# Routing beside the token loop, lists of slots by scatters to DRAM, and gathers ahead of scatters

### Which function is being tuned?

```python
h = tok(x)                                            # (64, 63, 512)
h = h + attn(layernorm(h))                            # 3 heads, softmax over keys, mean over heads, fc
xf = layernorm(h)
scores = softmax(xf @ gate_w)                         # 8 experts
sel = top_k(scores + expert_bias, 2)                  # 2 experts for a token
routed_in = xf[token_idx] * top_scores_sorted[:, None]   # rows sorted by expert
hh = silu(ragged_dot(routed_in, w1, counts)) * ragged_dot(routed_in, w3, counts)
out = (silu(xf @ sw1) * (xf @ sw3)) @ sw2             # shared expert, hidden size 448
out = out.at[token_idx].add(ragged_dot(hh, w2, counts))
return h + out
```

### What does the change do?

Routing of a group of four tiles is spread by VectorE over the token tiles of the next group (functions that run in the tile's steps as `in_hole`, `in_gap` and `in_pow`); ranks come from two small TensorE products for each group, with a running count for each expert in `cum`. Every expert has a region of its own in two DRAM lists, and GpSimd scatters (token number + 1, score) there, one indirect DMA for each tile and each of the two choices; a scatter to a list waits until the one before it has landed. The last tile makes a batch of its own. After the loop the rows of the lists that are in use are gathered, added and transposed. The lists are filled with zeros at the start. The weights of experts 0 and 1 are loaded during tiles 16 to 23, not after the loop. The last block's low part moves from GpSimd to VectorE. In the routed stage `y_sb` has two buffers, and GpSimd issues one more gather ahead of a scatter. The loop bodies on the engines now hold four tiles (on SyncE the loop is unrolled).

```diff
+            EARLY = TILES // 2
+            for i in range(TILES - 3):
...
+                if EARLY <= i < EARLY + 2 * KT:
+                    if i == EARLY:
+                        sp.wait_ge(s_cut, 16 * 2 * KT)
+                    load_block((i - EARLY) // KT, (i - EARLY) % KT)
 
             last = (TILES - 1) * P
...
+            def list_out(b, n, tiles, ahead=0):
+
+                pool.wait_ge(r_where, b + 1)
+                for t in tiles:
+                    for k in range(TOPK):
+                        pool.wait_ge(s_list[k], 16 * (LIST_ROWS // P) + 16 * (GROUP * b + ahead + t))
+                        pool.sem_inc(s_issue, 1)
+                        pool.indirect_dma_start(out=slots_dram[k][:, :],
+                                                out_offset=bass.IndirectOffsetOnAxis(ap=where[n][:, t, k:k + 1], axis=0),
+                                                in_=entry[n][:, t, k, :], in_offset=None).then_inc(s_list[k], 16)
+
+            def token_tile(i, attend, ffn, more=True, listing=None):
 
                 a, f = i + 1, i
                 if attend:
...
                     nc.gpsimd.tensor_tensor(rstd[:], varsum[:], neg_half[:], ALU.pow).then_inc(T["t_rstd"], 1)
                 if not ffn:
                     routing_constants()
+                if listing is not None:
...
+            def group(g, listed, before):
+                token_tile(g * GROUP, True, True, listing=(g - 2, 0, range(2, 4)) if before else None)
+                token_tile(g * GROUP + 1, True, True)
+                token_tile(g * GROUP + 2, True, True)
...
+            token_tile(i, True, True, listing=(LAST_GROUP - 2, 0, range(2, 4)))
+            token_tile(i + 1, True, True)
+            token_tile(i + 2, True, True, more=False, listing=(LAST_GROUP - 1, 1, range(0, 2)))
+            list_out(LAST_GROUP - 1, 1, range(2, 4))
+            list_out(LAST_GROUP, 2, range(GROUP - 1))
+            list_out(GROUPS, 3, range(1), ahead=-1)
+
+
+            pool.wait_ge(r_row, 1)
+            for k, to in enumerate((listed, listed_too)):
+                pool.wait_ge(s_list[k], 16 * (LIST_ROWS // P + TILES))
+                pool.indirect_dma_start(out=to[0:SLOT_TILES, :], out_offset=None, in_=slot_rows[k][:, :],
+                                        in_offset=bass.IndirectOffsetOnAxis(ap=row_idx[0:SLOT_TILES, 0:1], axis=0)
+                                        ).then_inc(s_listed, 16)
...
 
             def gather(t, c, first=False):
                 j = 2 * t + c
-                if not first:
+                if first:
+                    rows = slot_idx[:, j:j + 1]
+                else:
                     pool.wait_ge(R["e_xps"], j - 1)
...
-            def scatter(j, first=False):
+            def scatter(t, c, first=False):
+                j = 2 * t + c
...
                 pool.wait_ge(R["e_ysb"], j + 1)
+                if not (first and c == 0):
+                    pool.wait_ge(s_scatter, 16 * j)
                 pool.sem_inc(s_issue, 1)
-                pool.indirect_dma_start(out=out[:, :], out_offset=bass.IndirectOffsetOnAxis(ap=s_idx[:, 0:1], axis=0),
-                                        in_=y_sb[:], in_offset=None, compute_op=ALU.add).then_inc(s_scatter, 16)
+                pool.indirect_dma_start(out=out[:, :],
+                                        out_offset=bass.IndirectOffsetOnAxis(ap=s_idx[c][:, 0:1], axis=0),
+                                        in_=y_sb[c][:], in_offset=None, compute_op=ALU.add).then_inc(s_scatter, 16)
...
+            def slot_pair(t, first=False):
+                gather(t, 0)
+                scores(t - 1, 1)
+                scatter(t - 2, 0, first)
+                gather(t, 1)
+                scores(t, 0)
+                scatter(t - 2, 1, first)
...
+            with pool.Fori(3, SLOT_TILES // 2) as t:
+                slot_pair(t)
...
+            def exponentials(b, tiles=GROUP):
+                act_e.wait_ge(r_ez, b + 1)
+                A(z[:, 0:tiles], z[:, 0:tiles], ACT.Exp).then_inc(r_exp, 1)
+
...
+            def route_shift(b, f, tiles=GROUP):
+
+                dve.wait_ge(T["t_lg"], f + 1)
+                shifted(b, V.reduce_max(rmx[:, 0:tiles], lg[:, 0:tiles], axis=AX.X))
+                V.tensor_tensor(z[:, 0:tiles], lg[:, 0:tiles], over_e(rmx, tiles), ALU.subtract).then_inc(r_ez, 1)
+
+            def route_probabilities(b, tiles=GROUP):
+
+                dve.wait_ge(r_exp, b + 1)
+                normed(b, 1, V.reduce_sum(rsum[:, 0:tiles], z[:, 0:tiles], axis=AX.X))
+                normed(b, 2, V.reciprocal(rsum[:, 0:tiles], rsum[:, 0:tiles]))
+                normed(b, 3, V.tensor_tensor(prob[:, 0:tiles], z[:, 0:tiles], over_e(rsum, tiles), ALU.mult))
                 dve.wait_ge(s_bias, 16)
+                normed(b, 4, V.tensor_tensor(choice[:, 0:tiles], prob[:, 0:tiles],
+                                                 bias_bc.unsqueeze(1).broadcast_to([P, tiles, EXPERTS]), ALU.add))
+                square = [P, tiles, EXPERTS, EXPERTS]
+                normed(b, 5, V.tensor_tensor(ge[:, 0:tiles], choice[:, 0:tiles].unsqueeze(2).broadcast_to(square),
+                                                 choice[:, 0:tiles].unsqueeze(3).broadcast_to(square), ALU.is_ge))
+
+            def route_mask(b, tiles=GROUP):
+
+                square = [P, tiles, EXPERTS, EXPERTS]
+                masked(b, V.tensor_tensor(ge[:, 0:tiles], ge[:, 0:tiles],
+                                          before_e.unsqueeze(1).broadcast_to(square), ALU.mult))
+
+            def route_order(b, tiles=GROUP):
+
+                V.reduce_sum(ra[:, 0:tiles], ge[:, 0:tiles], axis=AX.X)
+                ordered(b, 1, V.reduce_sum(rb[:, 0:tiles], ge[:, 0:tiles].rearrange("p t e f -> p t f e"), axis=AX.X))
+                ordered(b, 2, V.tensor_tensor(ra[:, 0:tiles], ra[:, 0:tiles], rb[:, 0:tiles], ALU.subtract))
+
+            def route_choices(b, tiles=GROUP):
+
+                pair = [P, TOPK, tiles, EXPERTS]
+                chosen_by(b, 1, V.tensor_tensor(oh[:, :, 0:tiles], ra[:, 0:tiles].unsqueeze(1).broadcast_to(pair),
+                                                wanted.unsqueeze(2).broadcast_to(pair), ALU.is_equal))
+                chosen_by(b, 2, V.tensor_tensor(M[:, 0:tiles], oh[:, 0, 0:tiles], oh[:, 1, 0:tiles], ALU.add))
+                V.reduce_sum(S_e[:], M[:, 0:tiles].rearrange("p t e -> p e t"), axis=AX.X).then_inc(r_M, 1)
+
+            def route_counts(b, tiles=GROUP):
+
+                for t in range(1, tiles):
+                    summed(b, t, V.tensor_tensor(cum[:, t, :], cum[:, t - 1, :], M[:, t - 1, :], ALU.add))
+
+            def route_places(b, n, tiles=GROUP, at=0):
+
+                pair = [P, TOPK, tiles, EXPERTS]
+                dve.wait_ge(r_rank, b + 1)
+                place_by = bank[at][:, RANK:RANK + EXPERTS].unsqueeze(1).broadcast_to([P, tiles, EXPERTS])
+                placed_by(b, 1, V.tensor_tensor(pos[:, 0:tiles], cum[:, 0:tiles], place_by, ALU.add))
+                placed_by(b, 2, V.tensor_tensor(cum[:, 0, :], cum[:, 0, :],
+                                                bank[at][:, RANK + EXPERTS:RANK + 2 * EXPERTS], ALU.add))
+                placed_by(b, 3, V.tensor_tensor(tmp[:, :, 0:tiles], oh[:, :, 0:tiles],
+                                                pos[:, 0:tiles].unsqueeze(1).broadcast_to(pair), ALU.mult))
+                placed_by(b, 4, V.reduce_sum(pk[:, :, 0:tiles], tmp[:, :, 0:tiles], axis=AX.X))
+                if n == 0:
+                    for k in range(TOPK):
+                        dve.wait_ge(s_list[k], 16 * (LIST_ROWS // P) + 16 * GROUP * b)
+                V.tensor_scalar(where[n].rearrange("p t k -> p k t"), pk[:, :, 0:tiles], mask[:, 0:1], dump_at[:, 0:1],
+                                ALU.mult, ALU.add)
+
+            def route_entries(b, n, tiles=GROUP):
+
+                pair = [P, TOPK, tiles, EXPERTS]
+                placed_by(b, 5, V.tensor_tensor(tmp[:, :, 0:tiles], oh[:, :, 0:tiles],
+                                                prob[:, 0:tiles].unsqueeze(1).broadcast_to(pair), ALU.mult))
+                ins = V.reduce_sum(entry[n][:, :, :, 1].rearrange("p t k -> p k t"), tmp[:, :, 0:tiles], axis=AX.X)
+                if n == 0:
+                    ins = V.tensor_scalar(entry[n][:, :, :, 0], entry[n][:, :, :, 0], float(GROUP * P), None, ALU.add)
+                ins.then_inc(r_where, 1)
+
+            def token_tile(i, attend, ffn, before=True, first=False, last=False, u=0, in_hole=None, in_gap=None, in_pow=None):
...
                     V.scalar_tensor_tensor(out=act[:, 0:HID], in0=bank[6][:, 0:HID], scalar=0.5, in1=gate_t[:],
                                            op0=ALU.mult, op1=ALU.mult).then_inc(T["t_act"], 1)
                 if last:
-                    routing_probabilities()
+                    route_places(LAST_GROUP, 2, GROUP - 1)
+                    route_entries(LAST_GROUP, 2, GROUP - 1)
```

(193 more changed lines are left out.)

349 lines of the change are left out of this document (161 added, 188 removed).

### Where does the old version spend its time?

The page is one execution under the profiler, slowest core; times in us unless marked ns, Lnnn a source line. Parts: engine busy times, 40 slices in busy tenths (PEclk is TensorE's granted clock), DMA queues, the critical chain, the costliest instruction groups (busy, mean ns, idle before and its releaser), DMA issues.

```text
span 1219.9 us, 22494 instructions
## 1 busy us (share of the span) xinstructions
PE 1147.4 (94%) x6538; PEld 986.3 (81%) x6539; DVE 576.9 (47%) x1453; ACT 373.8 (31%) x940; POOL 392.9 (32%) x533
## 2 busy tenths in 40 slices
PE   8999999999999999975799999999889999999865
PEld 7868888888888888855688888888778888888754
DVE  0356666666666666679333333333223333333312
ACT  2234444444444444424221221221111221221201
POOL 1132322223333232323243343343233443343321
PEclk9999999999999999997899999999989999999978
DMA  9315555555555555549883333334943333333782
GB/s 339 138 62 199 188 194 192 195 183 181 181 181 181 194 196 195 189 171 347 253 244 60 69 60 61 69 61 90 354 90 66 69 58 62 69 60 60 218 246 27
DMA packets 51975, 184.59 MB, mean 151 GB/s; under 512 B 6900, under 2 KB 11508, under 8 KB 44150
## 3 DMA queue, kind: packets, MB, share of 16 engines
q1 hardware_dynamic: 36086, 147.13, 35.0%
q0 software_dynamic: 15872, 37.24, 16.7%
HBM read 102.52 MB, written 81.79 MB: 151 GB/s over the span
## 4 chain that ended last, share of the span: by engine, by line
PE 84%; DMA 8%; DVE 4%; issue 2%; SPq 1%; POOL 1%; ACT 0%; DVEq 0%; POOLq 0%; ACTq 0%
PE bank L1098 16%; PE bank L1099 15%; PE bank L1102 15%; PE bank L1116 11%; PE bank L1120 5%; DMA ring<-expert_parts 3%; PE bank L1108 3%; PE bank L1065 3%; DMA rows_out<-acc,s_idx 3%; PE bank L1262 2%; PE bank L1151 2%; PE bank L1121 2%; PE bank L1117 2%; PE bank L1196 2%; DMA h<-xn_rows,g_idx 2%; PE bank L1145 2%
## 5 line engine op out<-in xcount | busy, mean ns | idle before, releaser
L1098 PE MATMUL bank<-ring,xnT_hl 128*128 x560 | 213.2, 381 | 14.3 <-DMA ring<-expert_parts 11.9
L1099 PE MATMUL bank<-ring,xnT_hl 128*128 x560 | 205.2, 366 | 0.0
L539 POOL DMA_INDIRECT rows_out<-acc,s_idx x70 | 112.3, 1604 | 215.8 <-DVE acc L1005 215.8
L474 POOL TENSOR_TENSOR blk_hl<-cutting,blk_hl 128x1408 fp32r<-128x1408 f32 x32 | 103.0, 3218 | 208.5 <-ACT blk_hl L634 208.5
L692 ACT ACTIVATE hT_hl<-bank 128x512 fp32r<-128x512 f32 x70 | 42.0, 600 | 360.8 <-PE bank L1109 360.8
L1102 PE MATMUL bank<-ring,xnT_hl 128*128 x560 | 136.6, 366 | 0.0
L1014 DVE TENSOR_TENSOR hT_hl<-bank,hT_hl 128x512 fp32r<-128x512 f32 x70 | 48.4, 691 | 182.2 <-ACT hT_hl L692 182.2
L1098 PEld LDWEIGHTS bank<-ring,xnT_hl 128*128 128x128 f32 x560 | 106.8, 191 | 26.3 <-issue 17.4
L1116 PE MATMUL bank<-ring,hT_hl 128*128 x420 | 117.4, 416 | 2.1 <-issue 1.3
L1099 PEld LDWEIGHTS bank<-ring,xnT_hl 128*128 128x128 f32 x560 | 106.8, 191 | 8.6
L1102 PEld LDWEIGHTS bank<-ring,xnT_hl 128*128 128x128 f32 x560 | 106.3, 190 | 7.2
(11 more groups left out here) (242 smaller groups left out, 2182.9 us busy)
## 6 DMA issues: line engine op xcount, KB each, us to landing
expert_parts<-blk_hl SPq DMA_DIRECT2D x32, 1408.0 KB, 5.8
ring<-expert_parts SPq DMA_DIRECT2D x24, 1408.0 KB, 8.8
cutting<-in_wpack SPq DMA_DIRECT2D x32, 704.0 KB, 7.5
xn_rows<-xn SPq DMA_DIRECT2D x32, 256.0 KB, 5.2
rows_out<-acc SPq DMA_DIRECT2D x32, 256.0 KB, 4.3
ring<-expert_parts SPq DMA_DIRECT2D x8, 704.0 KB, 8.0
ring<-expert_parts SPq DMA_DIRECT2D x16, 224.0 KB, 8.6
fold<-in_WqT SPq DMA_DIRECT2D x3, 1024.0 KB, 8.9
```

The lines of the kernel that those rows point to most:

```text
L474: nc.gpsimd.tensor_tensor(blk_hl[:, 1, :], blk_raw, part(blk_hl, 0), ALU.subtract).then_inc(c_lo, 1)
L539: pool.indirect_dma_start(out=out[:, :], out_offset=bass.IndirectOffsetOnAxis(ap=s_idx[:, 0:1], axis=0), in_=y_sb[:], in_offset=None, comp ...
L1098: MM(dst, x[0], w[0], start=start and n == 0, stop=False)
L1099: MM(dst, x[0], w[1], start=False, stop=False)
```

### What were the times without the change?

| | |
|---|---|
| time of the runs | 1221.49 us (1217.22 to 1223.75) |
| profiled execution's own time, and its span | 1221.6 us, 1219.9 us |
| busy PE, PEld, DVE, ACT, POOL | 1147.4, 986.3, 576.9, 373.8, 392.9 us |
| PE busy and granted clock, 85 to 480 us (token loop) | 395.00 of 395.00 us, 1.00 |
| PE busy and granted clock, 540 to 550, 550 to 560 us | 4.73 us at 0.74, 0.00 us at 0.50 |
| PE busy and granted clock, 580 to 590, 590 to 600 us | 4.38 us at 0.78, 8.34 us at 0.70 |
| PE busy and granted clock, 900 to 950 us (routed stage) | 50.00 of 50.00 us, 1.00 |
| PE busy and granted clock, 870 to 900 us | 25.27 of 30.00 us, 0.89 |
| PE busy and granted clock, 1160 to 1180 us | 11.98 of 20.00 us, 0.84 |
| PE busy and granted clock, 1200 to 1220 us | 6.37 of 20.00 us, 0.76 |

### Faster or slower?

Change in run time: +0.37%.

The changed kernel took 1226.54 us (median of 20 runs, 1221.82 to 1231.66) beside 1221.87 us for the kernel before (20 runs, 1217.22 to 1225.43): ratio 1.0037, 95% interval 1.0023 to 1.005. It is a little slower, where 1198 us were forecast. The profiled execution took 1221.88 us and is among the fastest of its kernel, so the trace shows some 5 us less than the median.

A forecast was written before the change was run, and what follows sets the result against it. The prediction took TensorE to bound the token loop and most of the routed stage, with a serial stretch between; 1221 - 19 + 4 - 8 = 1198 us, 1184 to 1214 us 8 times in 10.

The forecast's parts named there:

- 4 us had been allowed: Token loop and before it: two small products a group, more constants and weight loads in tiles 16 to 23 cost about 4 us.
- The step that failed: Token loop, GpSimd: four list scatters about fill its 6.44 us idle before the split, with 1.75 us to spare.
- The forecast's own way to the slower side: Token loop: late list scatters push GpSimd past 1.75 us, each tile loses 1 us or more; 1228 us, chance of slower 0.05.
- VectorE's new steps: Token loop: the added routing steps fit VectorE's holes, such as one of 1.45 us.
- The change of stages: Last logits to first gather: most work moves into the loop, 30 of 49 us stay, about 19 us saved.
- The routed stage: Routed stage: gathers further ahead and a second result buffer give back some 8 us, with the clock.
- The early weight loads: Token loop, tiles 16 to 23: weight loads counted as a cost, within about 4 us shared with products and constants.
- The small terms: Loop and before it: rank products, constants and early weight loads together cost about 4 us.

### Why was the prediction wrong?

**The main cause.** 1198 us were forecast and 1226.54 us measured, because the token loop became 32 us longer, where 4 us had been allowed. GpSimd writes the lists in its in-order queue, and in two tiles of each group of four it has two token tiles to list. The second tile's scatters wait until the first tile's have landed (3.2 to 7.3 us in the loop), and the split of the expert weights and the power that the next tile's rows need stand behind them. With the lists split in four, so that the same 64 scatters are issued without that wait, the kernel took 1196.74 us (ratio to before 0.9789, 0.9749 to 0.9829). With the scatters of the first 26 tiles left out it took 1196.46 us. So the wait costs nearly all that was lost. That the time without it is the one that was forecast is partly luck: with four lists the loop was still 6.5 us longer than before and its start 4.9 us later, and the routed stage gained 15 us where 8 were forecast.

**The step that failed.** The prediction set four scatters against GpSimd's 6.44 us of idle time before the split, with 1.75 us to spare, and found that they about fill it. As issue time that was right: with four lists they take 4.9 us and the split still waits 1.26 us for ScalarE. The wait for the landing between the two pairs of scatters was left out of the sum, though the prediction used 3.7 us for a landing at the change of stages, and there as a serial cost. Four issues and one wait make 7.8 us at best (183.11 to 190.95 us in the first list tile) and 12.1 us at worst (453.75 to 465.87 us). The forecast's own way to the slower side came near this, GpSimd late past its 1.75 us in two tiles of four because scatters land late beside the loop's transfers; but even the shortest wait, 3.22 us, was enough. That this rival's 1228 us lies near the 1226.54 us measured is partly luck too: 32 us more in the loop and 19 us less at the change of stages, which it names, make 1234 us. Slower was given a chance of 0.05.

**A second way for the delay, not foreseen.** VectorE's new steps were taken to fit their holes at their usual length. But a subtraction on 32 elements a partition, 0.22 us in the median when it was moved to a later point of the tile, took 1.90 to 3.53 us when GpSimd's split ran beside it, and ended with the split. The kernel before shows such a case too, behind its loop: a product on 256 elements took 1.58 us while the split ran, its neighbours of that size 0.42 us.

```profile
536.94 3.28 POOL L474 TENSOR_TENSOR blk_hl<-cutting,blk_hl 128x1408 fp32r<-128x1408 f32 x1 [6.96 <-ACT blk_hl L634]
...
538.92 1.58 DVE L783 TENSOR_TENSOR scratch_F<-scratch_F 128x256 f32<-128x256 f32 x1
540.54 0.42 DVE L785 TENSOR_TENSOR scratch_F<-scratch_F,cutting 128x256 f32<-128x256 f32 x1
```

The Trainium skill, in "SBUF — State Buffer", section "Who interferes with whom", says that a VectorE instruction with two SBUF inputs contends with a GpSimd instruction that reads SBUF, and that the one that issues later waits for the whole of the other. The trace agrees that the subtraction, with two SBUF inputs, lasts to the end of the split (up to 3.53 us), while `hT_hl`'s subtraction, with one input in PSUM, keeps 0.69 us beside the split. In the two longest cases its record starts 0.1 and 0.2 us ahead of the split's, so the records do not show which of the two issued first. With this step and another (the mask, a product on 256 elements) moved to where VectorE waits for the power anyway, and the waits for the landings left as they are, the kernel took 1219.99 us (ratio to before 0.9977, 0.9949 to 1.0004, where the change has 1.0037). That is a part of the loss only, and it hangs on the first cause: with four lists the split is on time, the subtraction meets only its last 0.2 us and takes 0.26 us. How the 32 us divide between the two ways was not measured further.

**The change of stages: right in size, partly by luck.** 19 us less were forecast for the stretch between the loop's last logits and the first gather of the routed stage, with 30 of 49 us left; measured were 28.9 of 49.2 us. From the power for tile 31 to the first up product it went from 61.4 to 42.3 us, 19.1 us less. But a tile's scatters were put at 4 to 5 us, under the prices that the forecast took from its rows (1.11 + 0.94 + 3.7 = 5.75 us for one scatter alone); in the trace the pairs followed each other in 2.9 to 4.5 us. And about 12 of the 19.1 us hang on the early weight loads: with the loads put back behind the loop this stretch took 54.4 us, as the list rows and the first gather came late beside them.

**The routed stage: right in mechanism, probably too small in size.** 8 us were forecast for gathers ahead of scatters and the second result buffer. This part alone, in the kernel before, took 1208.69 us beside 1221.20 us (ratio 0.9899, 0.9862 to 0.9935), so about 12.5 us, with 8 us at the edge of the interval; TensorE's waits for gathered rows fell from 13.5 us to the 4.6 us of the first gather, and in the full change to 3.7 us.

**The early weight loads: half of the account was missing.** They were counted only as a cost beside the loop. With them put back behind the loop the kernel took 1236.29 us (ratio to before 1.0108, 1.0042 to 1.0175; the change has 1.0037, 1.0023 to 1.005). In the traces the loop was 2.9 us shorter without them, so the cost was there; but behind the loop the first gather then runs beside them and takes 8.81 us in place of 3.37 us, and that stretch is 12 us longer.

**The small terms: somewhat low.** 4 us were forecast for the rank products, the constants ahead of the loop and the early loads together. The rank products add 0.3 us in one tile of four (14.92 us against 14.62 us), about 2 us in all, and the early loads 2.9 us in the traces. The start is 1.4 us longer in the changed kernel's trace, and up to 5.7 us in those of its variants.

Taken together in the two traces (start, loop, change of stages, routed stage): +1.4 + 32.1 - 19.1 - 14.5 = -0.1 us, which is the difference of the two spans (1219.8 and 1219.9 us). The profiled execution is faster than the median of its kernel; where the other 4.7 us of the medians lie stays open.

### What carries over to other kernels?

When work is moved into an engine's idle time, sum everything that this engine will wait for there, and not its busy time alone: in an in-order queue a wait for a DMA to land (3.2 to 7.3 us here) holds up all that stands behind it, and here the spare time was 1.75 us. If the order of transfers allows it, let each wait on one that was issued a tile earlier (another list or buffer), as the four lists did. And look which engines' new steps will run beside each other: a step that fits a hole on its own can be stretched to the length of the other engine's instruction.

### What did the hardware show that was not expected?

A VectorE step of 0.22 us (its median when moved away) lasted 3.53 us beside a GpSimd elementwise instruction of 3.24 us. Scatters of 8 bytes a row, 128 rows, took 2.1 us at the least, 2.9 us in the median and 8.9 us at the most from issue to landing, so hardly less than the gathers of 2 KB a row (2.0, 3.4 and 11.2 us). And a wait of about 2 us in a stage that otherwise keeps TensorE busy could cost more than itself: behind one of 1.95 us the granted clock was 0.59 over the next 3 us, and the tile took 16.25 us without any list scatter in it. It did not always: of the six waits of 1.95 to 2.53 us between 270 and 475 us, four were followed by 3 us at a granted clock of 0.54 to 0.65 and two (2.30 and 2.31 us) by 3 us at 1.00.
